# Reordering TensorE's small work inside a chunk of a fused AdaLN, LoRA and gather-FFN kernel

### Which function is being tuned?

```python
# conditioner: a kernel for each sample, mixed from 8 by a small MLP with softmax
att = softmax(mlp(cond_128)); agg_w = einsum('bk,koi->boi', att, weight); agg_b = att @ bias_k
y = einsum('boi,bih->boh', agg_w, x) + agg_b[:, :, None]
# mixture of 8 LoRA experts of rank 64 over a 512 x 512 base matrix
base = einsum('bsi,oi->bso', y, W_org)
coeffs = softmax(((y.mean(axis=1) @ Wq.T) @ lora_keys.T) / sqrt(128))
h = einsum('bsi,eir->bser', y, lora_down)
x1 = x + base + einsum('be,bser,ero->bso', coeffs, h, lora_up)
# second block: grouped convolution of 9 taps, permutation, 16 heads of up, gelu, down
z = conv(x1, weight, groups=4, pad=4) + (cond_128 @ c_weight.T)[:, :, None] + bias[None, :, None]
t = einsum('bhd,hdm->bhm', z[:, perm].reshape(-1, 16, 32), up)
t = einsum('bhm,hmd->bhd', gelu(t), down)
out = x1 + t.reshape(-1, 512)[:, unperm]
```

### What was edited?

On TensorE, within a chunk i: the coefficient turn moves from ahead of the first LoRA down product to behind it and writes ps_b in place of ps_c (which is the bank ps_dn); the turns of z and x1 and both mixes of chunk i + 1 stand in one stretch behind step 1 of the first group's product, where the turns stood behind steps 1 and 3 and the mixes between the two groups' products; the scores stand behind step 3 of the second group's product, just ahead of the up product of the heads, where they stood behind step 4. VectorE adds the bias to both groups of the next y before it adds x to the first group's sum. The wait of the down product for the coefficients falls away.

```diff
--- before.py
+++ after.py
@@ -34,7 +34,7 @@
 HPT = P // DH
 TPF = BANK // TN
 NF = HT // TPF
-FILL_STEP, DOWN_STEP = 3, 2
+TURN_STEP, FILL_STEP = 1, 3
 WARM = 4, 1, 1, 1, 3
 SCORE_SCALE = 1.0 / (C * float(KD) ** 0.5)
 assert NCH % 2 == 0 and NG == 2 and NL == 2
@@ -630,10 +630,10 @@
                                  A("ident")[0:CB, 0:CB].unsqueeze(1).unsqueeze(1).broadcast_to([CB, P // R, PH, CB]),
                                  ALU.mult).then_inc(s_cf, 1)
 
-            def coef_turned(i):
+            def coef_turned(i, bank=ps_b):
                 ve.wait_ge(s_ct, i + 1)
                 ve.tensor_copy(coefT[:, :, :],
-                               ps_c[:, P:P + PH * CB].rearrange("p (t b) -> p t b", t=PH)).then_inc(s_cc, 1)
+                               bank[:, P:P + PH * CB].rearrange("p (t b) -> p t b", t=PH)).then_inc(s_cc, 1)
 
             def z_bias(j):
 
@@ -689,10 +689,11 @@
                 sums(i, more)
 
             def sums(i, more=True):
-                x1_sum(i, 0)
                 if more:
                     for g in range(NG):
                         y_full(i + 1, g)
+                x1_sum(i, 0)
+                if more:
                     for g in range(NG):
                         y_low(i + 1, g)
                     scores_softmax(i + 1)
@@ -839,7 +840,7 @@
             low(Wt_l[:, 0:2, :], stage_worg[:, 0:2, :], Wt_h[:, 0:2, :], 3)
             low(Wt_l[:, 2:4, :], stage_worg[:, 2:4, :], Wt_h[:, 2:4, :], 4)
             scores_softmax(0)
-            coef_turned(0)
+            coef_turned(0, ps_c)
             for n in range(NL):
                 h_full(0, n, ps_a[n])
             for n in range(NL):
@@ -917,11 +918,12 @@
                     last = mm(ps_c[0:CB, 0:E], ysum[:, r, :], route[:, r, :], start=r == 0, stop=r == PH - 1)
                 last.then_inc(s_sc, 1)
 
-            def turn_coef(i):
+            def turn_coef(i, bank=ps_b):
 
                 pe.wait_ge(s_cf, i + 1)
+                before(pe, s_x1, NG * i)
                 for h in range(P // R):
-                    last = mm(ps_c[R * h:R * h + R, P:P + PH * CB], ones[:, 0:R],
+                    last = mm(bank[R * h:R * h + R, P:P + PH * CB], ones[:, 0:R],
                               coef_d[:, h, :, :].rearrange("k t b -> k (t b)"), start=True, stop=True)
                 last.then_inc(s_ct, 1)
 
@@ -1016,8 +1018,6 @@
 
             def down_fill(j, f):
                 pe.wait_ge(s_ga, HPT * (NF * j + f + 1))
-                if f == 0:
-                    pe.wait_ge(s_cc, NCH if j is NCH - 2 else j + 3)
                 before(pe, s_oe, NF * j + f)
                 for t in range(TPF * f, TPF * f + TPF):
                     last = down_tile(t, ps_dn, TN * (t % TPF))
@@ -1147,9 +1147,21 @@
                               start=False, stop=True)
                 last.then_inc(s_kp, 1)
 
+            def turns_and_mix(i, more):
+                turn_z(i - 1)
+                turn_x1(i - 1)
+                if more:
+                    for g in range(NG):
+                        mix(i + 1, g)
+
+            def scores_and_up(i, more):
+                if more:
+                    scores(i + 1)
+                up_fill(i - 1, 0)
+
             def chunk(i, more=True, work=None):
+                lora_down(i, 0)
                 turn_coef(i)
-                lora_down(i, 0)
                 if there(i - 2):
                     down_fill(i - 2, 0)
                     up_fill(i - 2, 1)
@@ -1159,14 +1171,8 @@
                 conv(i - 1)
                 if there(i - 2):
                     down_fill(i - 2, 1)
-                base_up(i, 0, [(1, turn_z, i - 1), (PH - 1, turn_x1, i - 1)])
-                if more:
-                    for g in range(NG):
-                        mix(i + 1, g)
-                after = [(FILL_STEP, up_fill, i - 1, 0)]
-                if more:
-                    after.append((4, scores, i + 1))
-                base_up(i, 1, after)
+                base_up(i, 0, [(TURN_STEP, turns_and_mix, i, more)])
+                base_up(i, 1, [(FILL_STEP, scores_and_up, i, more)])
 
 
             pe.wait_ge(s_one, 2)
@@ -1229,7 +1235,7 @@
             pe.wait_ge(s_kc, 1)
             scores(0)
             lora_down(0, 1, ps_a[1])
-            turn_coef(0)
+            turn_coef(0, ps_c)
             for g in range(NG):
                 base_up(0, g, steps=range(PH))
             pe.wait_ge(s_mx[0], 16 * BG)
```

### Where does the old version spend its time?

The page is one execution under the profiler, slowest core; times in us unless marked ns, Lnnn a source line. Parts: engine busy times, 40 slices in busy tenths (PEclk is TensorE's granted clock), DMA queues, the critical chain, the costliest instruction groups (busy, mean ns, idle before and its releaser), DMA issues.

```text
span 271.1 us, 5514 instructions
## 1 busy us (share of the span) xinstructions
PE 261.1 (96%) x2064; PEld 199.4 (74%) x2064; DVE 110.9 (41%) x234; ACT 115.1 (42%) x204; POOL 76.1 (28%) x69
## 2 busy tenths in 40 slices
PE   6999999999999999999999999999999999999873
PEld 4869887778866878587858776888668785866862
DVE  6655585446335542325330733163325423113442
ACT  4433503131652276225733384428522762235440
POOL 4000000006040552137131814073405521365400
PEclk9999999999999999999999999999999999999999
DMA  6951382317142654356434546174526523564502
GB/s 185 292 225 37 89 204 58 97 77 189 26 120 45 201 87 118 37 175 123 129 39 140 141 67 116 77 193 59 116 48 196 85 44 36 175 124 74 58 15 65
DMA packets 31904, 29.70 MB, mean 110 GB/s; under 512 B 5258, under 2 KB 27146, under 8 KB 31890
## 3 DMA queue, kind: packets, MB, share of 16 engines
q1 hardware_dynamic: 26514, 22.16, 27.4%
q0 software_dynamic: 5376, 7.34, 17.1%
HBM read 13.50 MB, written 11.80 MB: 93 GB/s over the span
## 4 chain that ended last, share of the span: by engine, by line
PE 87%; issue 5%; DVE 2%; DMA 2%; ACT 1%; SPq 1%; POOL 0%; POOLq 0%
PE ps_b L965 10%; PE ps_b L967 9%; PE ps_b L966 9%; PE ps_a L980 7%; PE ps_up L939 6%; PE ps_a L908 6%; PE ps_a L984 6%; PE ps_a L988 6%; PE ps_up L995 5%; PE ps_dn L1013 4%; PE ps_up L960 2%; PE ps_up L948 2%; DMA index<-in_idx 1%; PE ps_a L1070 1%; PE ps_up L1094 1%
## 5 line engine op out<-in xcount | busy, mean ns | idle before, releaser
L377 POOL DMA_INDIRECT gat<-ztab,index x28 | 27.4, 980 | 118.1 <-issue 62.5
L386 POOL DMA_INDIRECT out_t<-oT,isc x28 | 44.4, 1585 | 42.0 <-ACT oT L485 35.6
L479 ACT ACTIVATE act<-ps_up 128x512 f32<-128x512 f32 x56 | 28.9, 604 | 10.6 <-PE ps_up L995 10.5
L665 DVE TENSOR_TENSOR x<-ps_b,xr 128x512 f32<-128x512 f32 x14 | 9.7, 692 | 52.9 <-PE ps_b L967 52.9
L449 ACT CAST y_h<-yf 128x512 fp32r<-128x512 f32 x16 | 9.8, 620 | 46.4 <-DVE yf L600 24.7
L651 DVE TENSOR_TENSOR hf<-ps_a,coefT 128x512 f32<-128x512 f32 x16 | 11.0, 691 | 37.4 <-PE ps_a L988 37.3
L965 PE MATMUL ps_b<-up_h,h_h 128*128 128x512 f32 x56 | 24.1, 430 | 0.0
L965 PE MATMUL ps_b<-Wt_h,y_h 128*128 128x512 f32 x56 | 23.9, 428 | 0.0
L980 PE MATMUL ps_a<-y_h,dw_h 128*128 128x256 f32 x128 | 22.8, 302 | 0.0
L966 PE MATMUL ps_b<-up_l,h_h 128*128 128x512 f32 x56 | 22.2, 396 | 0.0
L967 PE MATMUL ps_b<-up_h,h_l 128*128 128x512 f32 x56 | 22.1, 395 | 0.0
(11 more groups left out here) (195 smaller groups left out, 421.2 us busy)
## 6 DMA issues: line engine op xcount, KB each, us to landing
xs<-in_x SPq DMA_DIRECT2D x16, 256.0 KB, 2.9
x1p<-x SPq DMA_DIRECT2D x64, 64.0 KB, 2.2
ztab<-z SPq DMA_DIRECT2D x7, 512.0 KB, 2.6
out_t<-x1T SPq DMA_DIRECT2D x14, 256.0 KB, 2.8
stage_w<-in_down SPq DMA_DIRECT2D x2, 512.0 KB, 5.0
stage_w<-in_Wt SPq DMA_DIRECT2D x2, 512.0 KB, 7.8
act<-in_up SPq DMA_DIRECT2D x2, 512.0 KB, 9.5
mix_bias<-kern_b_tab SPq DMA_DIRECT2D x1, 768.0 KB, 6.4
```

The source lines that it names most:

```text
L377: pool.indirect_dma_start(out=gat[:, t, :], out_offset=None, in_=ztab[odd], in_offset=bass.IndirectOffsetOnAxis(ap=ig[:, t:t + 1], axis=0) ...
L386: pool.indirect_dma_start(out=out.rearrange("l (c t) -> (l c) t", t=TN), out_offset=bass.IndirectOffsetOnAxis(ap=isc[:, t:t + 1], axis=0), ...
L479: sc.activation(act[:, f, q, :], ps_up[q][:, :], ACT.Gelu).then_inc(s_ga, 1)
```

### What were the times without the change?

| what | before |
|---|---|
| median of 3 runs | 271.69 us (270.02 to 271.87) |
| the profiled execution | 272.93 us, its span 271.1 us |
| PE busy | 261.1 us, 96% of the span |
| DVE, ACT, POOL busy | 110.9, 115.1, 76.1 us |
| PE in the chain that ended last | 87% |
| one chunk in the loop (150.28 to 179.02) | 28.7 us, PE busy 28.7 us |
| granted TensorE clock | full in each slice |

### What happened to the run time?

Change in run time: +2.2%.

The kernel became slower: 277.65 us (median of 4 runs, 277.37 to 277.85) against 271.78 us, a ratio of 1.022 with a 95% interval of 1.019 to 1.026. The profiled execution took 277.37 us, with a span of 275.6 us.

A forecast was written before the change was run, and what follows sets the result against it. TensorE was taken to bound the kernel, busy 261.1 of 271.1 us. Exposed waits of +6.3 to +8.0 us less about 3 us for fewer tile shape changes gave net about +4 us: 275.7 us, range 271.8 to 278.8.

The forecast's parts named there:

- The main cause: Between a chunk's two group products: VectorE's read of shared ps_b, formerly free behind the mix, is exposed in chunks 1 to 6.
- The price of the waits: TensorE's wait for the ps_b readout: 1.05 to 1.33 us each in chunks 1 to 6, sum +6.3 to +8.0 us.
- its lower bound: Low end of one ps_b wait, 1.05 us: with nothing behind the last matmul the read may start earlier.
- 0.15 us to resume: TensorE after VectorE's read of ps_b: resumes about 0.15 us after VectorE ends, as in the tail.
- the gain: Fewer tile shape changes on TensorE: 0.45 us in each of 7 chunks, -3 us; with whole gaps, -5 us.
- half a gap: Coefficient turn and scores, moved next to down and up products: each saves about half of a 0.36 to 0.37 us gap.
- a little: Mix and turns in one stretch on TensorE: a small saving, counted within the 0.45 us a chunk.
- Coefficients later, mixes earlier: Coefficients used some 0.5 us later, covered by down and up products; earlier mixing readies y and scores sooner, off the path.

### Why was the prediction right in its direction and cause, and short in its size?

The prediction said: both group products of a chunk share one PSUM bank; with the mixes gone from between them, TensorE must wait until VectorE has read the bank; that costs six times 1.05 to 1.33 us; fewer changes of tile shape give back 0.45 us in each of seven chunks; net +4 us, 275.7 us. The time was 277.65 us, +5.9 us on 271.78.

**The main cause, as forecast.** TensorE stands still while VectorE reads the sum of the first group out of the bank into which the second group's product has to go. The profile after has six such waits with 5.9 us of idle, and none before. Moving the mixes alone lengthened a chunk of the kernel before from 28.77 to 30.10 us. In the changed kernel (29.79 us a chunk) the loss disappeared when the second product got a bank of its own (28.41 us), and also when the mixes went back between the products (28.42 us). A second reading of the bank, 0.69 us long, lengthened the chunk by 0.68 us. The move of the mixes took cover away; the mixes themselves cost what they did before.

The Trainium skill, page "PSUM — Partial Sum Buffer", section "PSUM bank collisions raise a hardware error", gives the rule that PSUM is to be guarded with semaphores by bank and quadrant of partitions, or simply by bank, and not by address. Here both products also use the same addresses, so without the wait the second would overwrite a sum not yet read; no run here took the wait away while keeping the shared bank, so what the rule warns of isn't shown.

**The price of the waits: the sum within the forecast, the reason for its lower bound wrong.** The prediction had the terms: 0.72 us from the start of the last matmul to the start of the readout, 0.69 us of readout, 0.15 us to resume, less the 0.23 us of a normal step, 1.33 us. It then took 1.05 to 1.33 us, because with nothing behind the last matmul the readout might start earlier. It starts no earlier than before the change: 0.72 us after the last matmul in chunks 3 to 6 and 0.43 us in chunks 1 and 2, with the mixes behind it or not. So a wait costs 1.35 us in the first four and 1.05 us in the other two, 7.5 us in all; the forecast was 6.3 to 8.0 us. That two chunks meet the lower bound is luck. TensorE resumed faster than assumed, 0.06 us after VectorE's end (153.05 to 153.11), but its next matmul came 0.34 us later in place of 0.23: 0.72 + 0.69 + 0.06 - 0.23 + 0.11 = 1.35 us.

The difference between 0.72 and 0.43 us lies in VectorE's queue. In the loop (chunks 3 to 6) the wait for the product sits on a register operation, and two instructions with waits that are long fulfilled stand between it and the addition. In chunks 1 and 2, and for the second group of every chunk, the addition itself carries the wait: 0.43 us. With the wait for the product written last, it got a wait instruction of its own, and the distance was 0.53 to 0.54 us everywhere: a chunk in the loop became 0.20 us shorter, while the waits in chunks 1 and 2 grew; the six together fell from 5.9 to 5.3 us. Before the change the order of these waits cost nothing, as nobody waited for that addition.

**The term that was mis-sized: the gain.** Forecast were 0.45 us a chunk, measured 0.35 us (28.77 less 28.42 with the mixes back in place), so 2.5 us in seven chunks and not 3. The prediction counted half a gap of 0.36 to 0.37 us for each of two small groups, coefficient turn and scores, and a little, some 0.09 us, for turns and mixes in one stretch. The rows bear out the first part. From the last matmul of a product across coefficient turn and first LoRA product to the start of the down product, before the change:

```profile
157.43 0.40 PE L967 MATMUL ps_b<-up_h,h_l 128*128 128x512 f32 x1
...
161.04 1.07 PE L1013 MATMUL ps_dn<-act,pb 128*32 128x256 f32 x16
```

and after:

```profile
160.12 0.40 PE L969 MATMUL ps_b<-up_h,h_l 128*128 128x512 f32 x1
...
163.32 0.30 PE L926 MATMUL ps_b<-coef_d,ones 8*64 8x32 f32 x4
163.56 1.07 PE L1015 MATMUL ps_dn<-act,pb 128*32 128x256 f32 x16
```

3.61 us became 3.44 us: 0.17 us. For the scores the distance from the last matmul of step 3 to the second of step 5 went from 2.90 us (152.89 to 155.79) to 2.72 us (155.76 to 158.48): 0.18 us. That is 0.35 us together, and nothing is left for the joined turns and mixes. Their own stretch agrees: from the first to the last matmul of the first group's product, with both turns in it and no mix, pass 7.20 us before the change (141.14 to 148.34) and 7.22 us with the turns joined (139.26 to 146.48, in the kernel with the mixes back in place).

The Trainium skill, "TensorEngine Tiling (Array Packing)", section "Tiling Modes", says that a change of tiling mode drains TensorE. The rows agree in direction: from a full product (128*128) to the up product of the heads (32*128) pass 0.32 us (152.89 to 153.21, before the change), and to the scores (128*8) again 0.32 us (155.76 to 156.08, after it), where matmuls of one kind start 0.23 us apart. Turns, mixes and group products are all 128*128 in the trace; joining them saved nothing.

**Coefficients later, mixes earlier: off the path, as forecast.** The changed kernel with the second product in a bank of its own has both, and its chunk is 0.36 us shorter than before.

**The sum.** Six waits of 7.5 us less seven times 0.35 us are +5.1 us. The two traces give +5.2 us between the first matmul of the first group product and the last of the last. The spans differ by 4.5 us, as the first product of the changed kernel began 0.71 us earlier in its profiled execution, and the medians by 5.9 us, with 271.78 us itself the median of runs from 270.02 to 273.61 us. So of the 1.9 us between the forecast and the medians the traces explain about 1.1: 0.7 us by the smaller gain, 0.4 us by waits above the middle of their range. What makes whole runs of the kernel before differ wasn't studied.

### What carries over to other kernels?

Before a piece of work is moved away from between two products that share a PSUM bank, ask what it covers: the readout of that bank is free only as long as TensorE has other work of at least its length plus the way there and back, here some 1.2 us (1.47 us from matmul to matmul less the 0.23 us of a normal step); the mixes held TensorE for 1.70 us. If the order is wanted for another reason, give the second product another bank; ps_a[0] was free here at that time, and the new order then had a chunk 0.36 us shorter than before. Where an engine comes onto the critical path, look at which instruction carries the decisive wait. It should be the working instruction itself: here 0.43 us from matmul to addition, against 0.54 us with a wait instruction of its own and 0.72 us with a register operation and two wait instructions behind it. Writing the decisive wait last in the source did not achieve this. Working out the register's value ahead of the wait might; no run tried it.

### What did the runs show of the hardware?

Semaphore waits that are already fulfilled aren't free when they stand behind the decisive one: in VectorE's loop, a register operation and two wait instructions put 0.31 us between the end of the last matmul and the addition (152.05 to 152.36), some 0.10 us for each. With one wait instruction left it was 0.12 us (152.76 to 152.88), and with the wait on the addition itself 0.02 us (92.78 to 92.80).

After the wait, TensorE started its first matmul 0.06 us after VectorE's addition ended, and the second 0.34 us behind the first, where matmuls of one product follow at 0.23 us.
